# A graph network's carry blocks: one stage of their own, or five per cycle inside the gather stage

## The chip, the cores and the metric

One core of a Trainium2 chip. The time is microseconds of device time for one launch of the whole program. The engines are PE (TensorE matmul; PEld its weight load), DVE (VectorE), ACT (ScalarE), POOL (GpSimd) and SP (SyncE, which only issues DMAs here). A "q" behind an engine's name means its instruction queue. Times inside the execution are counted from the span's start.

## The reference

A graph of 12500 nodes with 64 features and 400000 edges sorted by their target `dst`, each with 32 edge features. Cut to what matters:

```python
# pass 0
all_feat = concat([x[dst], x[src], edge_attr, u])
msg = relu(all_feat @ W1 + b1)                    # per edge
agg = segment_sum(msg, dst, N)                    # per node
x   = layernorm(x + relu(concat([x, agg, u]) @ W2 + b2))
# passes 1 and 2
h   = x @ W + b
agg = segment_sum(h[src] + edge_attr @ We + be, dst, N) + h
h   = batchnorm(relu(agg) + bias)
# at the end: layernorm(x + h)
```

## The kernel before

**Tables.** The product of pass 0 is split: per node a row `a_tab` (the part of x[dst], with the constants) and a row `b_tab` (the part of x[src]). For an edge, `q_tab` gets 96 numbers: 64 of b_tab[src] plus edge_attr times its weights, and the 32 edge features. The message is relu(q + a_tab[dst]).

**Gather stage** (`tile_cycle` on every engine). 3125 tiles of 128 edges are taken in 625 steps of S = 5 tiles; two steps are a unit, 8 units (16 steps) a cycle, 39 cycles and one step more. Per step POOL gathers five times 128 rows of b_tab by index (L605), PE makes the edge products (L732, L733), DVE adds the two in place (L1199), and per unit SP stores the rows to q_tab (L461) and loads the indices and edge features for the unit three further on (L433, L435). Four unit buffers rotate. In cycles 1 to 37 the same steps also build the adjacency matrices of passes 1 and 2: per step DVE makes two pairs of one-hots (`make_hot`, L1208, before and after the addition), PE multiplies them in eight-matmul groups (`build_batches`, L749), ACT copies the results out (L978), and twice per cycle, at units 0 and 4, SP stores a pair of blocks to HBM (`store_pair`, L454, two DMAs of 3136 KB). The order is written out by hand, engine by engine; every engine and every issuing queue works in order and waits on semaphores. PE makes the product two steps ahead, when the addition two steps before that product has been made.

**Carry stage.** The sum over edges of a node in pass 0 goes by groups of WM = 16 edges. 25000 groups lie in MOB = 196 blocks of 128, one group per partition. For a node whose edges reach over several groups, each group's share for its last target is summed, and a running sum with restarts goes over all groups. Per block: SP loads a window (128 partitions of 16 x 96 numbers, 768 KB, L507), POOL gathers the target's a_tab rows (L631), DVE makes the sums (`window_sums`: L1245 adds the target, L1248 masks the edge features, L1250 relu and mask, three halvings L1255, and L1257). Per four blocks (MG = 49 groups), PE turns the sums (L794), DVE scans 512 columns with a continuation row that SP loads (`m_scan`, L1264, L1265; `load_cont`, L492), PE turns back (L802), ACT copies (L999) and SP stores to `m_carry` (L501). The stage begins behind the gather stage, its order by SP being: a_node (L484), the continuations, windows up to four ahead, and x (L510) behind the window of block 8.

**Node stage.** For each of 98 node blocks, a gathered window (L642) goes through the same `window_sums`, the gathered carry is added (L650, L1300 to L1302), PE makes the node product, and DVE the layernorm and the bf16 parts. Then passes 1 and 2 run as dense products with the stored adjacency blocks (L850).

## Time and profile before

| | us |
|---|---|
| median of 3 runs (8773.38 to 8776.85) | 8776.42 |
| the profiled execution, its own time | 8776.17 |
| its span, first to last instruction | 8773.8 |
| gather stage, cycles 1 to 37 | 3701.2 |
| carry stage | 1122.8 |
| from the first node sum to the end | 3290.9 |

The stage lengths are ends of stretches in the view by windows. A line of instructions reads: line, engine, operation, output<-inputs, count, then busy us in all and mean ns of one, then the idle time of that engine just before them and what ended it. A timeline row is start, duration, engine, line, operation, with the idle time before it in brackets. A wait is put down to what came last.

### The profile page before, as it was taken

The page shows a single profiled execution, that of the slowest core. Times are in us where ns is not written, and L with a number is a line of the kernel's source. Part 1 is how long each engine was busy: PE and PEld are TensorE (multiplying, and loading weights), DVE is VectorE, ACT ScalarE, POOL GpSimd, SP SyncE. Part 2 cuts the span into 40 slices and gives each one's busy share as a digit, 9 for nine tenths or more (in the row PEclk, how much of TensorE's full clock was granted, in tenths as well). Part 3 has the DMA queues.
Part 4 walks back from the last instruction along what each step waited for, and adds up shares of the span by engine and source line. Part 5 has one row for each costly group of instructions (what it writes and reads, how often), then busy time and mean ns, then how long its engine had stood idle before and what let it go on. Part 6 is the DMA issues. An engine that isn't in the chain of part 4 may idle for free.

```text
span 8773.8 us, 147402 instructions
## 1 busy us (share of the span) xinstructions
PE 5249.8 (60%) x52767; PEld 4214.7 (48%) x52767; DVE 4953.6 (56%) x6731; ACT 2067.5 (24%) x5133; POOL 3999.9 (46%) x3983
## 2 busy tenths in 40 slices
PE   2146666666666666666401011222999999999996
PEld 2023333333333333333200000112999999999996
DVE  2147777777777777777399999998001111001113
ACT  0025555555555555555200000000000000000001
POOL 3777777777777777777622222443001110001111
PEclk7555555555555555555555555555999999999998
DMA  4136766666666666676654444434999999999996
GB/s 112 42 97 211 236 217 222 233 212 232 221 219 234 214 229 224 212 240 214 201 170 164 167 167 165 141 131 140 365 379 363 381 382 350 383 378 368 383 381 259
DMA packets 933517, 2113.83 MB, mean 241 GB/s; under 512 B 661392, under 2 KB 732646, under 8 KB 838462
## 3 DMA queue, kind: packets, MB, share of 16 engines
q1 hardware_dynamic: 774072, 1844.89, 56.1%
q0 software_dynamic: 137664, 259.86, 11.4%
q10 hardware_dynamic: 21696, 8.08, 0.6%
q8 instruction: 38, 0.62, 0.0%
q14 instruction: 47, 0.39, 0.0%
HBM read 1457.70 MB, written 654.73 MB: 241 GB/s over the span
## 4 chain that ended last, share of the span: by engine, by line
PE 35%; DVE 25%; DMA 15%; issue 12%; POOL 10%; SPq 1%; DVEq 1%; ACTq 0%; ACT 0%; POOLq 0%
PE psum L850 23%; DMA arena<-b_tab,arena 9%; POOL arena L605 7%; DVE arena L1255 6%; PE psum L732 5%; DVE edge_area L1208 4%; DVE arena L1245 4%; PE psum L749 4%; DVE arena L1250 4%; DMA arena<-adj 3%; DVE arena L1199 3%; DVE arena L1248 2%; PE psum L733 2%; POOL arena L617 2%; DMA arena<-in_src_steps 1%
## 5 line engine op out<-in xcount | busy, mean ns | idle before, releaser
L605 POOL DMA_INDIRECT arena<-b_tab,arena x3125 | 2986.7, 956 | 952.1 <-issue 940.8
L1208 DVE TENSOR_TENSOR edge_area<-psum,arena 128x1024 bf16<-128x1024 f32 x2368 | 2485.0, 1091 | 714.1 <-PE psum L749 714.1
L850 PE MATMUL psum<-arena 128*128 128x192 bf16 x29008 | 2448.7, 246 | 32.9 <-DMA arena<-adj 24.7
L850 PEld LDWEIGHTS psum<-arena 128*128 128x128 bf16 x29008 | 2402.7, 98 | 41.8 <-issue 38.6
L978 ACT CAST arena<-psum 128x392 bf16<-128x392 f32 x4736 | 1906.1, 494 | 1820.9 <-PE psum L749 1770.3
L749 PE MATMUL psum<-edge_area 64*128 64x98 bf16 x18944 | 1468.1, 271 | 594.5 <-ACT arena L978 580.9
L732 PE MATMUL psum<-w_edge,arena 96*128 96x288 f32 x1250 | 809.1, 751 | 1108.3 <-DVE arena L1199 1107.5
L749 PEld LDWEIGHTS psum<-edge_area 64*128 64x128 bf16 x18944 | 923.6, 122 | 919.3 <-issue 919.3
L669 POOL DMA_INDIRECT arena<-a_carry,a_carried x196 | 185.0, 944 | 2409.2 <-DVE arena L1373 1374.0
L1339 DVE TENSOR_REDUCE arena<-psum 128x64 f32<-128x192 f32 x296 | 104.1, 352 | 1699.5 <-PE psum L850 1113.9
L732 PEld LDWEIGHTS psum<-w_edge,arena 96*128 96x128 f32 x1250 | 312.5, 311 | 1233.0 <-issue 1232.8
L631 POOL DMA_INDIRECT arena<-a_tab,m_target x196 | 282.0, 1439 | 812.9 <-DVE arena L1245 806.1
L733 PE MATMUL psum<-w_edge,arena 64*128 64x192 f32 x1250 | 626.7, 603 | 0.0
L1199 DVE TENSOR_TENSOR arena<-psum,arena 128x480 f32<-128x480 f32 x625 | 405.6, 649 | 365.8 <-DMA arena<-b_tab,arena 346.8
L1255 DVE TENSOR_TENSOR arena<-arena 128x768 f32<-128x768 f32 (+2 forms) x882 | 551.2, 625 | 51.3 <-DVE arena L1250 0.5
L733 PEld LDWEIGHTS psum<-w_edge,arena 64*128 64x128 f32 x1250 | 311.4, 309 | 471.3 <-issue 471.3
L1026 ACT COPY arena<-psum 98x256 f32<-98x256 f32 x98 | 36.5, 373 | 1624.7 <-PE psum L874 1624.7
L802 PE MATMUL psum<-ident,arena 96*128 96x96 f32 x196 | 44.1, 380 | 554.7 <-DVE arena L1265 554.7
L1245 DVE TENSOR_TENSOR arena<-arena 128x1024 f32<-128x1024 f32 x294 | 356.9, 1214 | 31.0 <-DMA arena<-q_tab 30.8
L1250 DVE SCALAR_TENSOR_TENSOR arena<-arena,mask_area 128x1024 f32<-128x1024 f32 x294 | 357.6, 1216 | 0.0
L794 PE MATMUL psum<-ident,arena 128*96 128x128 f32 x196 | 75.4, 435 | 466.8 <-DVE arena L1257 466.8
L999 ACT COPY arena<-psum 128x384 f32<-128x384 f32 x49 | 23.5, 479 | 1190.3 <-PE psum L802 1190.3
(241 smaller groups left out, 2357.1 us busy)
## 6 DMA issues: line engine op xcount, KB each, us to landing
arena<-adj SPq DMA_DIRECT2D x592, 1568.0 KB, 8.8
adj<-arena SPq DMA_DIRECT2D x148, 3136.0 KB
q_tab<-arena SPq DMA_DIRECT2D x312, 480.0 KB
arena<-q_tab SPq DMA_DIRECT2D x195, 768.0 KB, 6.2
arena<-in_edge_t_steps SPq DMA_DIRECT2D x312, 192.0 KB
arena<-b_tab,arena POOLq DMA_INDIRECT x3125
arena<-m_cont SPq DMA_DIRECT2D x49, 192.0 KB, 3.0
m_carry<-arena SPq DMA_DIRECT2D x49, 192.0 KB, 3.4
```

Of the source, the lines that this page charges most:

```text
L605: nc.gpsimd.indirect_dma_start(rows[:, us, k, S - 1 - s, :], None, b_tab[:, :], bass.IndirectOffsetOnAxis(ap=index[:, us, 1 - k, s:s + 1], ...
L631: nc.gpsimd.indirect_dma_start(a_w[:, b % 4, :], None, a_tab[:, :], bass.IndirectOffsetOnAxis(ap=m_target[:, b:b + 1], axis=0)).then_inc(a ...
L732: mm(psum[:, half, 2 * W0:5 * W0], eat[:, us, 1 - k, 0, :], w_edge[:, :], start=True, stop=True)
L733: mm(psum[:, half, 0:2 * W0], eat[0:2 * C, us, 1 - k, 1, :], w_edge[0:2 * C, W0:3 * W0], start=True, stop=True)\
L749: one = mm(psum[:, bank + h, e * NB:(e + 1) * NB], hot_lo[at, d, b * BATCH + e, :], hot_hi[at, d, b * BATCH + e, :], start=True, stop=True)
L850: one = mm(psum[:, h, 0:3 * F], ring[:, r, n, :], xs[l][:, k, :], start=(k == 0 and not own), stop=(k == NB - 1))
L978: copy(stage[:, h2, h, :, column:column + BATCH], psum[:, 2 + 2 * b + h, 0:BATCH * NB].rearrange("p (e n) -> p n e", n=NB)).then_inc(kept, 1)
L1199: V.tensor_tensor(of, psum[:, k, 0:S * W0], of, ALU.add).then_inc(added, 1)
L1208: one = V.tensor_tensor(to[:, d, :, :], over(lanes, [P, HOT, n], 1), over(code, [P, HOT, n], 2), ALU.is_equal)
L1245: V.tensor_tensor(it, it, over(target, [P, WM, F], 1), ALU.add).then_inc(targeted, 1)
L1250: V.scalar_tensor_tensor(it, it, 0.0, over(mask, [P, WM, F], 2), ALU.max, ALU.mult).then_inc(relued, 1)
L1255: link(V.tensor_tensor(win[:, u, 0:n, :], win[:, u, 0:n, :], win[:, u, n:2 * n, :], ALU.add))
```

## The change

The carry stage is taken apart. Each cycle of 16 steps takes five of the 196 blocks, one by one: the window load, target gather, sums, a single turn, a scan over 128 columns, a single turn back, the copy and the store each have a fixed place between the steps. In cycle c the blocks 5c to 5c+4 are begun; blocks 5c+3 and 5c+4 are summed in the cycle behind. On DVE the sums stand behind the second one-hots of steps 1, 4, 7, 10 and 13, the scans behind those of 3, 6, 9, 12 and 15. On SP the block's loads and stores stand at the end of a unit's issues, so at units 0 and 4 behind the adjacency pair. On POOL the target gathers stand behind units 2 to 6. Two windows alternate, one in the former `edge_cat` area; `m_sum`, `m_run`, `m_contb` and `m_back` are single and PSUM bank 7 is used for both turns. The last blocks (193 to 195) are done behind the last step. a_node is loaded behind them, and x behind a_node. The node stage's code is the same, but its first four window gathers wait for no sums.

```diff
+            q_windows = q_tab.rearrange("(w i) f -> w (i f)", i=WM)
+            units_of = ((0, 1), (1, 2, 3), (3, 4), (4, 5, 6), (6, 7))
+
+            def load_over(c, n):
+                b = c * MC + n
+                wait(sp, summed, b + (0 if n == 0 else -2 if n == 1 else -1))
+                for uu in units_of[n]:
+                    sp.wait_ge(q_out[uu % 4], (c * 2 + uu // 4) * 16 + 16)
+                sp.nop(nofuse=True)
+                sp.dma_start(over_win[n % 2].rearrange("p i f -> p (i f)"), q_windows[some(b * P, P), :])\
+                    .then_inc(over_win_in[n], 16)
+
+            def load_cont(b):
+                wait(sp, m_scanned, b)
+                sp.nop(nofuse=True)
+                sp.dma_start(m_contb, m_cont[some(b * P, P)].partition_broadcast(W0)).then_inc(m_contb_in, 16)
+
+            def store_carry(b):
+                sp.wait_ge(m_back_kept, b + 1)
+                sp.nop(nofuse=True)
+                sp.dma_start(m_carry[some(b * P, P), :], m_back).then_inc(m_carry_out, 16)
+
+            def over_unit(c, uu):
+                old = not (isinstance(c, int) and c == 0)
+                b = c * MC
+                if uu == 0 and old:
+                    load_over(c - 1, 4)
+                    store_carry(b - 3)
+                    load_cont(b - 2)
+                elif uu == 0:
+                    load_cont(0)
+                elif uu == 2:
+                    load_over(c, 0)
+                    if old:
+                        store_carry(b - 2)
+                        load_cont(b - 1)
+                elif uu == 3 and old:
+                    load_cont(b)
+                elif uu == 4:
+                    load_over(c, 1)
+                    if old:
+                        store_carry(b - 1)
+                elif uu == 5:
+                    load_over(c, 2)
+                    store_carry(b)
+                    load_cont(b + 1)
+                elif uu == 6:
+                    load_cont(b + 2)
+                elif uu == 7:
+                    load_over(c, 3)
+                    store_carry(b + 1)
...
+                    over_unit(c, uu)
+            sp.wait_ge(conts_out, 80)
...
+            b = CYCLES * MC
+            load_over(CYCLES - 1, 4)
+            store_carry(b - 3)
+            load_cont(b - 2)
+            store_carry(b - 2)
+            load_cont(b - 1)
+            sp.wait_ge(summed, b)
+            sp.wait_ge(q_out[us], 16 * len(range(us, UNITS, 4)))
+            sp.dma_start(over_win[0][0:MW - b * P, :, :].rearrange("p i f -> p (i f)"), q_windows[b * P:MW, :])\
+                .then_inc(over_win_in[0], 16)
+            store_carry(b - 1)
+            load_cont(b)
+            store_carry(b)
...
+            sp.wait_ge(summed, MOB)
+            sp.dma_start(xn[:, :, :], a["x"].rearrange("(b p) f -> p b f", p=P)).then_inc(xn_in, 16)
...
+            def gather_target(c, n):
+                pool.wait_ge(over_target_made, c + 1)
+                if not (isinstance(c, int) and c == 0):
+                    pool.wait_ge(targeted, c * MC + (n + 1 - MC))
+                pool.nop(nofuse=True)
+                nc.gpsimd.indirect_dma_start(
+                    a_w[:, n, :], None, a_tab[:, :],
+                    bass.IndirectOffsetOnAxis(ap=over_target[:, n:n + 1], axis=0)).then_inc(a_w_in[n], 16)
...
+                if 2 <= uu < 2 + MC:
+                    gather_target(0, uu - 2)
...
+            def over_turn(b):
+                pe.wait_ge(summed, b + 1)
+                wait(pe, m_back_kept, b)
+                pe.nop(nofuse=True)
+                nc.tensor.transpose(psum[0:W0, 7, 0:P], m_sum, ident[:, :]).then_inc(m_turned, 1)
+
+            def over_back(b):
+                pe.wait_ge(m_scanned, b + 1)
+                pe.nop(nofuse=True)
+                nc.tensor.transpose(psum[:, 7, 256:256 + W0], m_run, ident[0:W0, 0:W0]).then_inc(m_backed, 1)
+
+            def over_step(c, j):
+                b = c * MC
+                if not (isinstance(c, int) and c == 0):
+                    if j == 0:
+                        over_back(b - 3)
+                    elif j in (2, 5):
+                        over_turn(b - 2 + j // 5)
+                    elif j in (4, 7):
+                        over_back(b - 2 + j // 7)
+                if j in (8, 11, 14):
+                    over_turn(b + (j - 8) // 3)
+                elif j in (10, 13):
+                    over_back(b + (j - 10) // 3)
...
+            def over_keep(b):
+                act.wait_ge(m_backed, b + 1)
+                if not (isinstance(b, int) and b == 0):
+                    act.wait_ge(m_carry_out, b * 16)
+                copy(m_back, psum[:, 7, 256:256 + W0]).then_inc(m_back_kept, 1)
+
+            def over_step(c, j):
+                b = c * MC
+                if not (isinstance(c, int) and c == 0):
+                    if j == 0:
+                        over_keep(b - 3)
+                    elif j in (4, 7):
+                        over_keep(b - 2 + j // 7)
+                if j in (10, 13):
+                    over_keep(b + (j - 10) // 3)
...
+            def window_sums(k, it, mask, target, to):
+                of, ea = it[:, :, 0:F], it[:, :, F:W0]
+                V.tensor_tensor(of, of, over(target, [P, WM, F], 1), ALU.add).then_inc(targeted, 1)
+                V.tensor_tensor(ea, ea, over(mask, [P, WM, C], 2), ALU.mult).then_inc(masked, 1)
+                dve.wait_ge(targeted, k + 1)
+                V.scalar_tensor_tensor(of, of, 0.0, over(mask, [P, WM, F], 2), ALU.max, ALU.mult).then_inc(relued, 1)
+                dve.wait_ge(masked, k + 1)
+                dve.wait_ge(relued, k + 1)
+                for d, n in enumerate((WM // 2, WM // 4, WM // 8)):
+                    V.tensor_tensor(it[:, 0:n, :], it[:, 0:n, :], it[:, n:2 * n, :], ALU.add).then_inc(halved, 1)
+                    dve.wait_ge(halved, k * 3 + (d + 1))
+                V.tensor_tensor(to, it[:, 0, :], it[:, 1, :], ALU.add).then_inc(summed, 1)
+
+            def over_target_of(c, n):
+                if not (isinstance(c, int) and c == 0):
+                    dve.wait_ge(a_w_in[MC - 1], c * 16)
+                V.tensor_copy(over_target[:, 0:n], m_target[:, some(c * MC, n)]).then_inc(over_target_made, 1)
+
+            def over_sums(c, n):
+                b = c * MC + n
+                dve.wait_ge(over_win_in[n], c * 16 + 16)
+                dve.wait_ge(a_w_in[n], c * 16 + 16)
+                wait(dve, m_turned, b)
+                window_sums(b, over_win[n % 2], m_mask[:, some(b, 1), :].rearrange("p o i -> p (o i)"), a_w[:, n, :], m_sum)
+
+            def over_scan(b):
+                dve.wait_ge(m_turned, b + 1)
+                dve.wait_ge(m_contb_in, b * 16 + 16)
+                if not (isinstance(b, int) and b == 0):
+                    dve.wait_ge(m_backed, b)
+                    V.tensor_copy(carry[:, :], m_run[:, P - 1:P]).then_inc(carried_on, 1)
+                    dve.wait_ge(carried_on, b)
+                V.tensor_tensor_scan(m_run, m_contb, psum[0:W0, 7, 0:P], carry[:, 0:1], ALU.mult, ALU.add)\
+                    .then_inc(m_scanned, 1)
+
+            def over_step(c, j):
+                b = c * MC
+                old = not (isinstance(c, int) and c == 0)
+                if j == 1:
+                    if old:
+                        over_sums(c - 1, 3)
+                    over_target_of(c, MC)
+                elif j in (3, 6) and old:
+                    over_scan(b - 2 + j // 6)
+                elif j == 4 and old:
+                    over_sums(c - 1, 4)
+                elif j in (7, 10, 13):
+                    over_sums(c, (j - 7) // 3)
+                elif j in (9, 12, 15):
+                    over_scan(b + (j - 9) // 3)
...
+            over_target_of(CYCLES, 1)
+            for n in (3, 4):
+                over_sums(CYCLES - 1, n)
+                over_scan(CYCLES * MC - MC + n)
+            over_sums(CYCLES, 0)
+            over_scan(CYCLES * MC)
```

## Rows read from the trace of the kernel before

**Rows 1.** The page: busy us and share of the span of each engine.
```profile
PE 5249.8 (60%) x52767; PEld 4214.7 (48%) x52767; DVE 4953.6 (56%) x6731; ACT 2067.5 (24%) x5133; POOL 3999.9 (46%) x3983
```

**Rows 2.** Busy time by stretch; first the stretch's ends and its length.
```profile
563.30:4264.50 3701.20, 2314.01 (x21283) 1430.72 (x21284) 2778.15 (x2958) 1902.89 (x4728) 2798.39 (x2964) 0.50 0.67 221
...
4360.30:5483.10 1122.80, 109.52 (x392) 59.46 (x392) 1047.87 (x1474) 23.47 (x49) 287.83 (x199) 0.50 0.49 168
```

**Rows 3.** Instructions by line: gather stage, then one of the whole page.
```profile
L605 POOL DMA_INDIRECT arena<-b_tab,arena x2964 | 2799.0, 944 | 903.1 <-issue 891.8 <-DMA arena<-in_src_steps 11.3
...
L1208 DVE TENSOR_TENSOR edge_area<-psum,arena 128x1024 bf16<-128x1024 f32 x1183 | 1441.5, 1219 | 714.1 <-PE psum L749 714.1
...
L1199 DVE TENSOR_TENSOR arena<-psum,arena 128x480 f32<-128x480 f32 x593 | 384.7, 649 | 212.5 <-DMA arena<-b_tab,arena 212.0
...
L794 PE MATMUL psum<-ident,arena 128*96 128x128 f32 x196 | 75.4, 435 | 466.8 <-DVE arena L1257 466.8
```

**Rows 4.** Timeline of one step of the gather stage, DVE and PE.
```profile
2000.97 0.65 DVE L1199 TENSOR_TENSOR arena<-psum,arena 128x480 f32<-128x480 f32 x1
...
2001.53 2.09 DVE L1208 TENSOR_TENSOR edge_area<-psum,arena 128x1024 bf16<-128x1024 f32 x2
...
2004.80 2.10 DVE L1208 TENSOR_TENSOR edge_area<-psum,arena 128x1024 bf16<-128x1024 f32 x2 [1.18 <-PE psum L749]
...
2006.83 0.65 DVE L1199 TENSOR_TENSOR arena<-psum,arena 128x480 f32<-128x480 f32 x1
...
2007.72 1.30 PE L732 MATMUL psum<-w_edge,arena 96*128 96x288 f32 x2 [1.05 <-DVE arena L1199]
```

**Rows 5.** Timeline at unit 4 of a later cycle: the addition, then SP's issues.
```profile
2024.53 0.65 DVE L1199 TENSOR_TENSOR arena<-psum,arena 128x480 f32<-128x480 f32 x1
...
2027.96 0.85 SPq L454 DMA_DIRECT2D adj<-arena  x2
...
2037.56 0.38 SPq L461 DMA_DIRECT2D q_tab<-arena  x1
2038.25 7.65 SPq L433 DMA_DIRECT2D arena<-in_src_steps  x1
```

**Rows 6.** DMA view: 2038 to 2046 us, 2046 to 2048.5 us, 4379 to 4384 us.
```profile
q1 hardware_dynamic: 130, 3.01, 93.2%
...
q1 hardware_dynamic: 1170, 0.43, 62.9%
...
DMA packets 377, 1.65 MB, mean 331 GB/s; under 512 B 40, under 2 KB 40, under 8 KB 377
```

**Rows 7.** Timeline of a carry block in the carry stage, DVE and POOL.
```profile
5439.23 1.22 DVE L1245 TENSOR_TENSOR arena<-arena 128x1024 f32<-128x1024 f32 x1
5440.36 0.68 DVE L1248 TENSOR_TENSOR arena<-arena,mask_area 128x512 f32<-128x512 f32 x1
5440.71 1.15 POOL L631 DMA_INDIRECT arena<-a_tab,m_target  x1 [4.06 <-DVE arena L1245]
5440.97 1.22 DVE L1250 SCALAR_TENSOR_TENSOR arena<-arena,mask_area 128x1024 f32<-128x1024 f32 x1
...
5444.44 0.14 DVE L1264 COPY carry<-arena 96x1 f32<-96x1 f32 x1
5444.62 1.27 DVE L1265 TENSOR_TENSOR_SCAN arena<-arena,carry,psum 96x512 f32<-96x512 f32 x1
```

**Rows 8.** Timeline around the start of the carry stage, SP and DVE.
```profile
4361.57 0.81 SPq L484 DMA_DIRECT2D arena<-a_tab  x1
4363.59 13.69 SPq L492 DMA_DIRECT2D arena<-m_cont  x2
...
4383.87 1.23 DVE L1245 TENSOR_TENSOR arena<-arena 128x1024 f32<-128x1024 f32 x1 [22.96 <-DMA arena<-q_tab]
```

**Rows 9.** Window loads of line L507: time from issue to landing.
```profile
DMA to landing us min/median/max: 4.0/6.2/21.6
```

More of the change, by code:

```diff
@@ L169, in build @@
         hot_hi = edge_area(2 * HOT * P * 2, (2, HOT, NB), bf16)
+        a_w = arena(161952, (MC, F))
+        over_target = arena(161952 + MC * F * 4, (MC,), i32)
+        over_win = [edge_area(2 * HOT * (P + NB) * 2, (WM, W0)), over_area(0, (WM, W0))]
+        over_at = WM * W0 * 4
+        m_contb = over_area(over_at, (P,), fp32, W0)
+        m_run = over_area(over_at + P * 4, (P,), fp32, W0)
+        m_sum = over_area(over_at + 2 * P * 4, (W0,))
+        m_back = over_area(over_at + 2 * P * 4 + W0 * 4, (W0,))
+        before, shift, wrap = (over_area(n * P * 4, (P,)) for n in range(3))
         win_lo = arena(0, (AB, WA), i32)
@@ L289, in build @@
         m_back_kept = sem("m_back_kept")
-        m_carry_out = [sem(f"m_carry_out{h}") for h in range(2)]
+        m_carry_out = sem("m_carry_out")
         m_carry_in_s = [sem(f"m_carry_came{h}") for h in range(2)]
@@ L623, in _ @@
                         gather_step(c, uu, k)
+                    if 2 <= uu < 2 + MC:
+                        gather_target(c, uu - 2)
             gather_step(CYCLES, 0, 0)
+            gather_target(CYCLES, 0)
             for h in range(2):
-                pool.wait_ge(a_out[h], 16 * NG // 2)
                 pool.wait_ge(adj_out[h], 32 * BUILD)
-            for b in range(MOB):
-                wait(pool, targeted, b - 3)
-                nc.gpsimd.indirect_dma_start(
-                    a_w[:, b % 4, :], None, a_tab[:, :],
-                    bass.IndirectOffsetOnAxis(ap=m_target[:, b:b + 1], axis=0)).then_inc(a_w_in[b % 4], 16)
             q_windows = q_tab.rearrange("(w i) f -> w (i f)", i=WM)
@@ L639, in gather_window @@
             def gather_window(b):
-                u = (MOB + b) % 4
-                pool.wait_ge(summed, MOB + b - 3)
+                u = b % 4
+                wait(pool, summed, MOB + b - 3 if b >= 4 else 0)
                 nc.gpsimd.indirect_dma_start(
@@ L655, in _ @@
                 gather_window(b)
-            for h in range(2):
-                pool.wait_ge(m_carry_out[h], 16 * len(range(h, MG, 2)))
+            pool.wait_ge(m_carry_out, 16 * MOB)
             for b in range(NB):
@@ L993, in _ @@
                 keep_cycle(c)
-            for g in range(MG):
-                act.wait_ge(m_backed, g + 1)
-                if g >= 2:
-                    act.wait_ge(m_carry_out[g % 2], 16 * (g // 2))
-                copy(m_back[:, g % 2, :, :].rearrange("p b f -> p (b f)"), psum[:, 2 + g % 2, 0:4 * W0]).then_inc(m_back_kept, 1)
+            keep_cycle(CYCLES - 1, False)
+            for b in range(MOB - 4, MOB):
+                over_keep(b)
             def root(g):
```

123 lines of the change are left out of this document (24 added, 99 removed).

## The prediction, made before the change was run

> **What bounds the kernel now.** I read the busy line of the page first: no engine is full over the span (PE 60%, DVE 56%, POOL 46%) [rows 1], so the bound differs by stage. Cutting the span by stage shows the two that matter here [rows 2]: the gather stage, cycles 1 to 37, takes 3701.2 us, so 3701.2 / 37 = 100.03 us per cycle, with DVE busy 2778 and POOL 2798; the carry stage, 1122.8 us, has DVE busy 1047.9 and the rest nearly idle. The carry stage is DVE-bound.
>
> The rows by line say what paces the gather stage [rows 3]. POOL never waits: a gather (L605) takes 0.944 us and is followed by 0.30 of issue, (2799.0 + 903.1) / 2964 = 1.249 us each, and 80 of them make 99.9 us, the cycle. DVE waits 212 us for gathers and 714 us for PE's building matmuls (L749). So POOL sets the pace by a little. The timeline of one step shows what DVE and PE would need alone [rows 4]: additions start at 2000.97 and 2006.83, 5.86 us apart. In that, DVE ends its second pair of one-hots 2.65 us after the addition starts (2001.53 + 2.09), waits 1.18 for PE, and begins the next addition 2.03 after beginning the next pair. Alone, this chain makes 16 x 5.86 = 93.8 us per cycle, 6 less than POOL.
>
> **What the change takes away.** The carry stage ends at 5483.1 and begins behind the last addition at 4360.3: 1122.8 us [rows 2]. What comes back is the tail. Three blocks (193, 194, 195) remain behind the last step, each a sum of 5.21 us, a turn, a scan, a turn back, a store and a load of the next continuation on SP, partly in a row: I take 24 us, between 16 (three sums alone) and 40. Then SP loads a_node and, only now, x (which was loaded under the carry blocks), 3136 KB each. The row for a_node [rows 8]: issued at 4361.57, and SP can get nothing else through until 4363.59 + 13.69 = 4377.28, so 15.7 us. Two are 31.4, with issue and completion 34. DVE waits for both, where the end of the old stage waited for neither. Net: 1122.8 - 24 - 34 = 1064.8 us saved. The memsets and the first four window gathers lie under that wait.
>
> **What it adds to a cycle on DVE.** A block's sum is 5.21 us from start to the next instruction (5439.23 to 5444.44) [rows 7]; the carry copy 0.14 and a scan of 512 columns 1.27, so one of 128 about 0.3. Each item stands behind the second one-hots of its step, where DVE then idles 1.18 us. A scan with its copy (0.5) fits into this, at no cost; its cover is that idle. A sum does not: the step becomes 2.65 + 5.21 + 2.03 = 9.89, that is 4.03 more, and five make 20.2. The copy of the targets adds 0.2 (nearest row the 0.14 copy). DVE-PE cycle: 93.8 + 20.2 + 0.2 = 114.2 us. Register work for the moving addresses has no row for these instructions; I take nothing, and up to 0.5 us per block for the range. The split of each group of four into single transposes costs PE 0.44 us for a turn [rows 3] and, with fewer columns, no more for one back; before its next product PE idles 1.05 [rows 4]. ACT's copies of 96 columns fit in the half of the stage in which it is idle [rows 2]. PE and ACT: nothing, unless what they wait for is late.
>
> **POOL.** Five target gathers: 5 x 1.25 = 6.2, cycle 106.2. Beside the sums a gather was 1.15 long instead of 0.94 [rows 7]; about 21 meet one, 4 us. 110.6 is below 114.2, so POOL is no longer the bound. Its new waits (targets copied, block targeted) let it run one to two units ahead of DVE, enough. The Trainium skill, "SBUF — State Buffer", section "SBUF: two separate sides", says that DVE and GpSimd hold a shared port exclusively for a whole instruction, in some cases also with two SBUF inputs. By that, POOL would stand for the 26 us of sums in each cycle. The trace speaks against it here: the gather at 5440.71 began inside L1248 and ended at 5441.86, before L1250 did (5442.19) [rows 7].
>
> **SP's queue, the step that decides.** At unit 4 SP issues the index and edge loads, the adjacency pair, and only then the window of block 1, which DVE wants one step later. The addition of step 9 starts at 2024.53, the pair is issued at 2027.96 [rows 5]. What comes behind it on the queue stands: the q_tab store issued at 2037.56 has no packets between 2038 and 2046 (the queue moved 130 packets of 3.01 MB, some 23 KB each), and 1170 small ones right afterwards [rows 6]; SP's next index load hung until 2045.90 [rows 5]. Two stores of 3136 KB so hold the queue until about 2046.5, 22.0 us from the addition. The window is 768 KB; the queue moved 1.65 MB in 5 us with windows [rows 6], so 2.4, and with 4.0 from issue to landing at the least [rows 9] some 1.6 go to completion. It lands at 22.0 + 2.4 + 1.6 = 26.0. DVE asks for it at 5.86 + 2.65 = 8.5. **It stands 17.5 us per cycle** (15.5 if the load needs 2 less, 19 if the gathers that follow crowd it). Behind DVE stand PE (its next product needs the next addition) and ACT; POOL fills the unit buffers that are loaded and then stands too.
>
> At unit 0 the same happens with another victim. Behind the pair come window 4, the carry's store and the continuation for the scan at step 3, which lands at 26.4 from the addition of step 1. DVE is there after 2.65 + 5.21 + 0.2 + 2.03 = 10.1, a step 5.86, and 2.65: 18.6. It stands 7.8, of which the idle not needed any more gives back 0.7: 7.1 us. The other loads have 8 us or more and no pair ahead of them: nothing, at most 3 us for each of three. SP's waits at these places (sums, stores landed) are met by then, but the index loads of the next unit are held; POOL is two units ahead.
>
> **Sum.** Cycle: 114.2 + 17.5 + 7.1 = 138.8, or 38.8 more than 100.03. 37 x 38.8 = 1435, less 7 for cycle 1, which has no pair at unit 0. Cycles 0 and 38 build nothing and are held by POOL: 6 us for five gathers. 8776.2 + 1435 - 7 + 6 - 1064.8 = 9145. The profiled execution (8776.17, span 8773.8) is within 0.3 us of the median of 8776.42.
>
> **Rivals.** (A) *The queue does not reach DVE, which alone is the bound.* If windows get through within 8.5 us, a cycle is 114.2 and the time 8776 + 524 + 6 - 1065 = 8241, much faster. For it: DVE sums fill exactly the idle that the stage has. Against it: the store without packets [rows 6]. It decides as soon as both waits together are under 14.4 us, since the saving of 1065 - 6 + 7 pays 28.8 us in each of 37 cycles. (B) *A part of the waits*, 10 to 16 us, because with POOL ahead the pair drains quicker: 8600 to 8850, either sign. (C) *POOL held by DVE's sums* and no queue wait: 106.2 + 26 = 132.2, 37 x 32.2 = 1191, time 8908. It is by that rule of the skill; the rows give it little. (D) *More loads late*: 3 us at three more places, 9 per cycle, 333 more, 9478.
>
> **Chances.** Forecast 0.74, with its own bounds 9050 (waits 22, nothing else) to 9340 (register work 2.5, waits 27.5, tail 40); A 0.08; B 0.05; C 0.02; D 0.11. The range 8930 to 9410 leaves out A, most of B and the end of D. A measurement here tells 0.2% (18 us) from no change. Faster 0.11 (A and part of B), same 0.01, slower 0.88.
>
> **What would show it.** In the profile after: the carry stage gone, with under 70 us between the last addition and the first node sum; adjacency pairs 69 us apart on average instead of 50; DVE's longest waits before the add of targets (window, about 17 us, once per cycle) and before the scan (about 8, once), none on gathers; POOL idle 30 us per cycle where it never was; block sums 5.2 us. Wrong is the forecast if cycles are below 129 us: then the queue did not hold, or the window came before the pair was out. If DVE waits for L605's gathers, POOL's part was wrong.

## The result and the profile after

The changed kernel takes 9218.11 us (median of 8 runs, 9213.75 to 9221.4) where the kernel before takes 8774.25: ratio 1.0505, 95% interval 1.0494 to 1.0516. It is slower by 444 us; the forecast was 9145.

The same code stands at other lines now. DVE: the addition L1278, the one-hots L1287, a block's sums L1292, L1293, L1295 (before: L1245, L1248, L1250), L1299 (the halvings) and L1301, carry copy and scan L1320 and L1322. POOL: the gathers of b_tab L660, of the targets L647. SP: index load L438, pair L459, window L471, continuation row L477, q_tab store L518. PE: the edge products L785 and L786, the building L802, the turn L823. In the experiments they are shifted by a few lines.

The page after, first its busy times, then the share of the chain that ended last, then one group of DVE (busy, mean ns, idle before and what ended it), then landing times of three DMAs:

```profile
PE 5281.5 (57%) x52767; PEld 4223.8 (46%) x52767; DVE 4992.1 (54%) x7065; ACT 2075.2 (23%) x5280; POOL 4155.3 (45%) x3983
...
PE psum L913 22%; DMA over_area<-m_cont 10%; DMA over_area<-q_tab 9%; DVE edge_area L1287 7%; DMA arena<-adj 3%; PE psum L785 3%; DVE arena L1278 3%; DVE edge_area L1299 2%; PE psum L802 2%; DVE arena L1299 2%; POOL arena L674 2%; DVE edge_area L1295 1%; DVE edge_area L1292 1%; SPq L440 1%; PE psum L786 1%
...
L1292 DVE TENSOR_TENSOR over_area<-over_area,arena 128x1024 f32<-128x1024 f32 x78 | 95.0, 1218 | 653.6 <-DMA over_area<-q_tab 653.6
...
adj<-arena SPq DMA_DIRECT2D x148, 3136.0 KB, 15.3
...
edge_area<-q_tab SPq DMA_DIRECT2D x117, 768.0 KB, 6.2
...
over_area<-q_tab SPq DMA_DIRECT2D x78, 768.0 KB, 21.3
```

The busy lines hardly differ from those of before [rows 1], POOL's by most (155.4 us more, see the last section): the work is the same, the idle time is not. Two transfers that held next to nothing of the chain before (28 us of 8774 for windows, nothing for the continuation row), now hold 9% and 10% of it. The landing times have to be read with care, as the trace has them for only a part of the loads, and the medians mix blocks. One by one, the window of block 1 (`over_area`, issued at unit 4) lands after about 21.3 us and that of block 4 (`edge_area`, issued at unit 0) after about 21.2, both behind a pair; that of block 2 (`edge_area`, unit 5) lands after 4.5 to 6.3. For blocks 0 and 3 the cycles' rows have no time. Block 4's window is as late as block 1's, but DVE wants it only at step 4, so nobody waits for it.

By stretch (same columns as [rows 2]): cycles 1 to 37, cycle 38, and from the last addition on:

```profile
577.20:5767.60 5190.40, 2447.14 (x21665) 1495.10 (x21666) 3800.95 (x4661) 1932.52 (x4913) 3219.77 (x3157) 0.50 0.58 191
5767.60:5869.00 101.40, 37.18 (x92) 17.14 (x88) 38.23 (x63) 4.41 (x13) 74.85 (x71) 0.50 0.65 203
```

A cycle is 5190.4 / 37 = 140.28 us instead of 100.03. DVE is busy 3801 of 5190, so neither it nor POOL (3220) is full. The account from span to span:

| stretch | before | after | difference |
|---|---|---|---|
| to the start of cycle 1 | 563.3 | 577.2 | +13.9 |
| cycles 1 to 37 | 3701.2 | 5190.4 | +1489.2 |
| cycle 38 and the last step | 95.8 | 101.4 | +5.6 |
| from the last addition to the first node sum | 1122.8 | 61.5 | -1061.3 |
| the rest | 3290.7 | 3286.5 | -4.2 |

In all +443.2, the spans differ by 442.9. So the change saves what it should, and loses 1489 in the cycles. Who waits there (waits of cycles 1 to 37, us in total, times, longest):

```profile
POOL arena L660 <- DMA arena<-in_src_steps: 913.4, 73, 20.7
DVE over_area L1292 <- DMA over_area<-q_tab: 646.8, 37, 18.5
...
ACT over_area L1052 <- DMA m_carry<-over_area: 517.1, 37, 15.6
...
DVE carry L1320 <- DMA over_area<-m_cont: 377.0, 105, 9.4
DVE edge_area L1287 <- PE psum L802: 317.3, 302, 1.3
...
DVE arena L1278 <- DMA arena<-b_tab,arena: 0.3, 1, 0.3
```

DVE waits once per cycle for the window, 646.8 / 37 = 17.5 us, and for continuation rows 377.0 / 37 = 10.2, while its 212 us of waits for gathers [rows 3] are gone. POOL, which stood 0.3 us per cycle for index loads before, stands about 25 now. ACT's wait for the landed carry store lies beside DVE's: step 10 below is longer by DVE's own wait and no more.

The timeline of one cycle shows both places. Step 9's addition, SP at unit 4, the wait, and the addition of step 11:

```profile
3314.28 0.65 DVE L1278 TENSOR_TENSOR arena<-psum,arena 128x480 f32<-128x480 f32 x1
...
3317.72 0.85 SPq L459 DMA_DIRECT2D adj<-arena  x2
3318.92 0.99 SPq L471 DMA_DIRECT2D over_area<-q_tab  x1
...
3320.13 0.65 DVE L1278 TENSOR_TENSOR arena<-psum,arena 128x480 f32<-128x480 f32 x1
...
3340.34 1.23 DVE L1292 TENSOR_TENSOR over_area<-over_area,arena 128x1024 f32<-128x1024 f32 x1 [17.55 <-DMA over_area<-q_tab]
...
3347.64 0.65 DVE L1278 TENSOR_TENSOR arena<-psum,arena 128x480 f32<-128x480 f32 x1
...
3414.67 0.15 DVE L1320 COPY carry<-over_area 96x1 f32<-96x1 f32 x1 [8.31 <-DMA over_area<-m_cont]
```

The window is there 3340.34 - 3314.28 = 26.1 us behind step 9's addition; 26.0 was the forecast. The last row is the scan of step 3 in the next cycle. The gaps between the starts of the additions, as medians over cycles 2 to 37 taken from the rows of that line (before L1199; cycle 1 has no pair at unit 0 and took 132.8 us, so the mean over all is the 140.3 above), give a table that also serves for the experiments. "Step 10" is from the addition of step 10 to that of step 11:

| kernel | cycle | step 3 | step 10 | step 12 |
|---|---|---|---|---|
| before | 100.0 | 8.32 | 5.94 | 5.87 |
| changed | 140.5 | 13.83 | 27.35 | 6.16 |
| e1_window_first | 129.7 | 14.16 | 10.77 | 11.72 |
| e2_unit0_first | 132.6 | 5.86 | 27.53 | 6.07 |
| e3_both_first | 122.3 | 5.86 | 10.72 | 12.51 |
| e4_pair_on_act | 124.0 | 7.04 | 17.73 | 5.90 |
| e5_cont_before_pair | 116.5 | 5.86 | 10.64 | 5.86 |
| e6_no_halving | 111.3 | 6.62 | 9.21 | 5.87 |
| e8_pair_split | 123.7 | 5.86 | 18.67 | 5.94 |
| e9_all_and_split | 115.5 | 5.86 | 10.59 | 5.86 |
| e10_sums_in_two | 114.2 | 5.87 | 10.50 | 5.86 |
| e11_no_target_gathers | 108.3 | 5.86 | 7.89 | 5.86 |
| e12_act_quarters | 128.6 | 5.86 | 16.71 | 5.87 |

### The profile page after: what moved, and what is told of

Its sections match the earlier page's. It is cut to its first block, busy times and chain, and to the rows that moved or that the text cites. A ratio compares the mean times of both kernels' runs of the same rounds, so it can differ in the third digit from the quotient of the medians.

```text
span 9216.7 us, 152710 instructions
## 1 busy us (share of the span) xinstructions
PE 5281.5 (57%) x52767; PEld 4223.8 (46%) x52767; DVE 4992.1 (54%) x7065; ACT 2075.2 (23%) x5280; POOL 4155.3 (45%) x3983
## 4 chain that ended last, share of the span: by engine, by line
PE 30%; DVE 25%; DMA 24%; issue 11%; SPq 5%; POOL 4%; DVEq 2%; ACT 0%; ACTq 0%; POOLq 0%
PE psum L913 22%; DMA over_area<-m_cont 10%; DMA over_area<-q_tab 9%; DVE edge_area L1287 7%; DMA arena<-adj 3%; PE psum L785 3%; DVE arena L1278 3%; DVE edge_area L1299 2%; PE psum L802 2%; DVE arena L1299 2%; POOL arena L674 2%; DVE edge_area L1295 1%; DVE edge_area L1292 1%; SPq L440 1%; PE psum L786 1%
## 5 line engine op out<-in xcount | busy, mean ns | idle before, releaser
L660 POOL DMA_INDIRECT arena<-b_tab,arena x3125 | 3239.7, 1037 | 1886.5 <-issue 971.4
L1287 DVE TENSOR_TENSOR edge_area<-psum,arena 128x1024 bf16<-128x1024 f32 x2368 | 2482.0, 1089 | 318.8 <-PE psum L802 317.3
L785 PE MATMUL psum<-w_edge,arena 96*128 96x288 f32 x1250 | 809.7, 751 | 2476.4 <-DVE arena L1278 2476.3
L802 PE MATMUL psum<-edge_area 64*128 64x98 bf16 x18944 | 1466.2, 272 | 595.9 <-ACT arena L1041 584.8
L785 PEld LDWEIGHTS psum<-w_edge,arena 96*128 96x128 f32 x1250 | 313.4, 311 | 2614.2 <-issue 2614.0
L802 PEld LDWEIGHTS psum<-edge_area 64*128 64x128 bf16 x18944 | 925.5, 122 | 919.1 <-issue 919.1
L786 PE MATMUL psum<-w_edge,arena 64*128 64x192 f32 x1250 | 627.5, 604 | 0.0
L786 PEld LDWEIGHTS psum<-w_edge,arena 64*128 64x128 f32 x1250 | 311.6, 309 | 472.3 <-issue 472.3
L1292 DVE TENSOR_TENSOR over_area<-over_area,arena 128x1024 f32<-128x1024 f32 x78 | 95.0, 1218 | 653.6 <-DMA over_area<-q_tab 653.6
L1278 DVE TENSOR_TENSOR arena<-psum,arena 128x480 f32<-128x480 f32 x625 | 403.4, 646 | 58.3 <-DMA arena<-b_tab,arena 50.1
L878 PE MATMUL psum<-ident,arena 128*64 128x128 f32 x98 | 23.8, 421 | 492.2 <-DVE arena L1401 492.2
L696 POOL DMA_INDIRECT arena<-q_tab,m_window x98 | 154.2, 1573 | 335.8 <-DVE arena L1301 330.5
L1320 DVE COPY carry<-over_area 96x1 f32<-96x1 f32 x195 | 28.5, 146 | 420.2 <-DMA over_area<-m_cont 378.5
L647 POOL DMA_INDIRECT arena<-a_tab,arena x196 | 185.9, 948 | 140.7 <-DVE arena L1306 92.2
## 6 DMA issues: line engine op xcount, KB each, us to landing
over_area<-q_tab SPq DMA_DIRECT2D x78, 768.0 KB, 21.3
```

Of the source, the lines that this page charges most:

```text
L647: nc.gpsimd.indirect_dma_start(a_w[:, n, :], None, a_tab[:, :], bass.IndirectOffsetOnAxis(ap=over_target[:, n:n + 1], axis=0)).then_inc(a_ ...
L660: nc.gpsimd.indirect_dma_start(rows[:, us, k, S - 1 - s, :], None, b_tab[:, :], bass.IndirectOffsetOnAxis(ap=index[:, us, 1 - k, s:s + 1], ...
L785: mm(psum[:, half, 2 * W0:5 * W0], eat[:, us, 1 - k, 0, :], w_edge[:, :], start=True, stop=True)
L786: mm(psum[:, half, 0:2 * W0], eat[0:2 * C, us, 1 - k, 1, :], w_edge[0:2 * C, W0:3 * W0], start=True, stop=True)\
L802: one = mm(psum[:, bank + h, e * NB:(e + 1) * NB], hot_lo[at, d, b * BATCH + e, :], hot_hi[at, d, b * BATCH + e, :], start=True, stop=True)
L1278: V.tensor_tensor(of, psum[:, k, 0:S * W0], of, ALU.add).then_inc(added, 1)
```

## The experiments

The theory: the adjacency pair, 6.4 MB in two stores, holds SP's queue for 17 us, and what is issued behind it is late by that. The rivals: the DMA engines are full whatever the order; the late loads are slow by themselves; POOL has become the bound. All kernels start from the changed one. Ratios are to the kernel before in the same series.

**e1_window_first.**

```diff
+                    if uu == 4:
+                        over_unit(c, uu)
                     if uu == 4 and build_now:
                         store_pair(c * 2 - 2, 0)
                     if uu == 0 and built_before:
                         store_pair(c * 2 - 3, 1)
-                    over_unit(c, uu)
+                    if uu != 4:
+                        over_unit(c, uu)
```

> Only at unit 4, SP issues the window, the carry's store and what else belongs to the blocks before the adjacency pair. Theory (the pair holds SP's queue in order): DVE's wait of 17.55 us for the window of block 1 goes, step 10 falls from 27.35 to 9.9 us, the cycle from 140.3 to about 122.8, the time to 9218 - 37 x 17.5 = 8570. Rival (DMA engines are simply full around this point, whatever the order): the wait shrinks by a few us at most, time above 9050. Rival (POOL comes next at about 118 per cycle) says the same 8570, since 122.8 is above it.

8813.34 us, ratio 1.0044 (1.0028 to 1.0061). The wait for the window is gone (34.6 us in the whole run), step 10 is 10.8; so far the theory holds. But the cycle fell by 10.8 and not 17.5, and the time is 243 us above the expected 8570: step 12, whose scan needs a row that is issued at unit 5, rose from 6.2 to 11.7. DVE's waits in one cycle (timeline):

```profile
3329.79 0.15 DVE L1323 COPY carry<-over_area 96x1 f32<-96x1 f32 x1 [9.15 <-DMA over_area<-m_cont]
...
3379.19 1.23 DVE L1295 TENSOR_TENSOR over_area<-over_area,arena 128x1024 f32<-128x1024 f32 x1 [0.59 <-DMA over_area<-q_tab]
...
3401.37 0.15 DVE L1323 COPY carry<-over_area 96x1 f32<-96x1 f32 x1 [6.32 <-DMA over_area<-m_cont]
```

As long as DVE stood for the window, unit 5 came after the pair was out. Without that stand the next load behind the pair is the victim.

**e2_unit0_first.** The same edit with `uu == 0` for `uu == 4`.

> Only at unit 0, the blocks' issues stand before the pair. Theory: the scan's wait of 8.3 us at step 3 goes, step 3 falls from 13.8 to 5.9, the cycle to 132.3, the time to 9218 - 36 x 8.0 = 8930. Rival (the continuation row, a broadcast of 512 bytes to 96 partitions, is slow by itself): the wait stays and the time is above 9150.

8935.24 us, ratio 1.0183 (1.0166 to 1.02), 5 us from the expected 8930. Step 3 is 5.86. Here nothing else is late: the next load for a block comes at unit 2, over 30 us behind unit 0.

**e3_both_first.**

```diff
+                    over_unit(c, uu)
                     if uu == 4 and build_now:
                         store_pair(c * 2 - 2, 0)
                     if uu == 0 and built_before:
                         store_pair(c * 2 - 3, 1)
-                    over_unit(c, uu)
```

> Both places. Theory with DVE as the next bound: cycle 140.3 - 17.5 - 8.0 = 114.8, time 9218 - 647 - 288 = 8283. Theory with POOL as the next bound: 85 gathers at 1.25 = 106.2, and five times per cycle a gather that takes 3 to 3.8 us instead of 0.94 where it meets the sums, some 12 us: cycle 118, time about 8400, and DVE waits for gathers again. The queue theory falls if it is above 8800.

8547.63 us, ratio 0.9744 (0.9728 to 0.976): faster than both kernels by order of issue alone, and still 265 us above the expected 8283. POOL is not the reason. Its rows from 1500 to 4200 us (count, busy, mean ns, idle):

```profile
L660 POOL DMA_INDIRECT arena<-b_tab,arena x1768 | 1801.3, 1019 | 732.4 <-issue 525.5 <-DMA arena<-in_src_steps 206.9
```

It stands 206.9 us for indices. What is left is step 12, at 12.5.

**e4_pair_on_act.** `store_pair` moves to ACT, behind the copies of steps 7 and 15 of the cycle:

```diff
             def keep_cycle(c, build_now=True):
                 for j in range(CYCLE):
                     if build_now:
                         keep_batches(c, j)
+                        if j == 7:
+                            store_pair(c * 2 - 2, 0)
+                        if j == 15:
+                            store_pair(c * 2 - 1, 1)
```

> The pair is issued by ACT, behind the copies that fill it, on ACT's own DMA queue; SP's order is otherwise that of the changed kernel. Theory (the order within SP's queue is what holds the window): the window shares the DMA engines with the pair and lands in 6 to 12 us instead of 21, DVE waits 0 to 4 us, cycle 114 to 120, time 8280 to 8480. Rival (the engines' bandwidth is what holds it): the window still lands after 18 us or more and the time stays above 9000.

8629.19 us, ratio 0.9834 (0.9817 to 0.985). Between the two: the wait for the window is 7.84 us. The timeline shows that its reason isn't the one that I had given:

```profile
3362.27 0.84 ACTq L1063 DMA_DIRECT2D adj<-arena  x2
...
3371.29 0.65 DVE L1284 TENSOR_TENSOR arena<-psum,arena 128x480 f32<-128x480 f32 x1
...
3372.11 0.41 SPq L518 DMA_DIRECT2D q_tab<-arena  x1
3372.72 7.15 SPq L438 DMA_DIRECT2D arena<-in_src_steps  x1
...
3382.22 0.35 SPq L471 DMA_DIRECT2D over_area<-q_tab  x1
```

The window, once issued at 3382.22, was used at 3387.64. It was late because SP hung for 7.15 us at the index load, with the pair no longer on its queue. The DMA view of 3373 to 3380 us (queue, packets, MB, share) has ACT's queue (q10) beside SP's (q1):

```profile
q10 hardware_dynamic: 101, 2.41, 93.6%
...
q1 hardware_dynamic: 50, 0.02, 1.0%
```

SP's q_tab store got 50 packets of 384 bytes out, all of them in the last 4 of these 7 us, where ACT's queue has 54; just after the pair, in 2 us, SP's queue moved 842. So the packets of the two queues alternate, and next to 24 KB packets small ones stand almost as long as behind them. The gain of e4 is then probably for the most part that ACT issues the pair 9.0 us before the addition of step 9, where SP issues it 3.4 us after it. Neither the theory (only the order within SP's queue) nor the rival (nothing helps) is right as stated.

**e5_cont_before_pair.** e3, and in `over_unit`:

```diff
                 elif uu == 4:
                     load_over(c, 1)
                     if old:
                         store_carry(b - 1)
+                    load_cont(b + 1)
                 elif uu == 5:
                     load_over(c, 2)
                     store_carry(b)
-                    load_cont(b + 1)
```

> As e3_both_first, and the continuation row for the scan of step 12 is loaded at unit 4 before the pair instead of at unit 5 behind it. Theory (after the reordering the pair, still 17 us long, holds this row: e3's step 12 is 12.5 us instead of 6.2): step 12 falls to about 6, the cycle from 122.3 to 116, the time to 8548 - 37 x 6.4 = 8311. Rival (POOL is the bound of e3, and the row only seems late because everything is): cycle and time unchanged within 20 us.

8346.3 us, ratio 0.9513 (0.9497 to 0.9529). It is 35 us above the expected 8311. Step 12 is 5.86 and the cycle 5.7 shorter than e3's; a wait of about 1 us for the window of step 13 appeared in its place (28.2 us in 29 cycles). The rival falls: one small row, moved by one unit, is worth 201 us.

**e6_no_halving.** e5, and the loop of three halvings in `window_sums` is skipped for the carry blocks.

```diff
-            def window_sums(k, it, mask, target, to):
+            def window_sums(k, it, mask, target, to, halve=True):
...
-                for d, n in enumerate((WM // 2, WM // 4, WM // 8)):
+                if halve:
+                    for d, n in enumerate((WM // 2, WM // 4, WM // 8)):
...
-                window_sums(b, over_win[n % 2], m_mask[:, some(b, 1), :].rearrange("p o i -> p (o i)"), a_w[:, n, :], m_sum)
+                window_sums(b, over_win[n % 2], m_mask[:, some(b, 1), :].rearrange("p o i -> p (o i)"), a_w[:, n, :], m_sum, False)
```

> As e5_cont_before_pair; in the carry blocks the three halving sums (L1299, 1.95 us per block) are left out, so the carries are sums of two rows instead of sixteen. If DVE's chain is the bound, all of it lies on the path: 5 x 1.95 = 9.8 per cycle, 37 x 9.8 = 361 less than e5. If POOL is (85 gathers at 1.25 = 106, and the ones that meet sums longer), the cycle falls by under 3 us, about 100 in all.

8162.13 us, ratio 0.9303 (0.9287 to 0.9318): 184 less than e5, between the two. The steps with sums fell by 2.0 us each (step 4 from 9.86 to 7.90, step 7 from 9.94 to 7.92), as DVE's chain would have it. But steps 3 and 11 rose, with waits for gathers, and POOL hardly stood for anything (4.6 us from 1500 to 4900 us):

```profile
L660 POOL DMA_INDIRECT arena<-b_tab,arena x2371 | 2397.3, 1011 | 722.8 <-issue 718.3 <-DMA arena<-in_src_steps 4.6
```

(2397.3 + 722.8) / 2371 = 1.316 us each, and 85 make 111.9, about the cycle of 111.3. So e5 is bound by DVE's chain at 116.5, and POOL's own 111 to 112 stands 5 us below.

**e7_tail_loads.** e5, with a_node loaded in cycle 38 behind unit 3, and x by ACT's queue:

```diff
+                    if uu == 3 and isinstance(c, int) and c == CYCLES - 1:
...
+                        sp.dma_start(a_node[:, :, :], a_tab.rearrange("(b p) f -> p b f", p=P)).then_inc(a_node_in, 16)
...
+                if b == MOB - 3:
+                    for u in range(4):
+                        act.wait_ge(q_out[u], 16 * len(range(u, UNITS, 4)))
+                    act.dma_start(xn[:, 0:92, :], a["x"].rearrange("(b p) f -> p b f", p=P)[:, 0:92, :]).then_inc(xn_in, 16)
```

> As e5_cont_before_pair; a_node is loaded in cycle 38 behind unit 3 instead of behind the last carry block, and 92 of x's 98 blocks by ACT's queue behind block 193. Theory: DVE's wait of 32.7 us before the first node sum is the two loads, 13.7 us each on the queue, and goes to under 5: 28 us less than e5. Rival (the wait hides the node stage's first gathers of carries and windows, which come next): under 10 us less.

8322.23 us, ratio 0.9486 (0.9471 to 0.9502), 24 less than e5. From the last addition to the first node sum it takes 5032.60 - 4997.77 = 34.8 us (starts in the timeline) instead of e5's 5056.97 - 4994.52 = 62.4; the wait right before that sum fell from 33.1 to 4.0. DVE waits 4.4 for a continuation row that now shares the engines with x.

**e8_pair_split.** The changed kernel; the first matrix of each pair stays at units 4 and 0, the second goes behind the blocks' issues of units 6 and 2:

```diff
                     if uu == 4 and build_now:
-                        store_pair(c * 2 - 2, 0)
+                        store_one(c * 2 - 2, 0, 0)
                     if uu == 0 and built_before:
-                        store_pair(c * 2 - 3, 1)
+                        store_one(c * 2 - 3, 1, 0)
                     over_unit(c, uu)
+                    if uu == 6 and build_now:
+                        store_one(c * 2 - 2, 0, 1)
+                    if uu == 2 and built_before:
+                        store_one(c * 2 - 3, 1, 1)
```

> The changed kernel's order at units 0 and 4, but the pair is split: one matrix of 3136 KB stays there, the other is stored two units later, behind the blocks' issues. If the time that the pair holds the queue goes by its size (17 us for two), both waits shrink by 8.6 us: the window's from 17.5 to 9, the scan's from 8.3 to nothing, cycle 140.3 - 16.9 = 123.4 with nothing new late, time 9218 - 37 x 8.6 - 36 x 8.3 = 8601. If the wait is a fixed cost of a load behind a store, it stays within 3 us of 17.5.

8603.54 us, ratio 0.9803 (0.9787 to 0.982), the expected 8601. In one cycle the wait for the window is 8.83 us, and step 3 is 5.86:

```profile
3385.72 1.23 DVE L1295 TENSOR_TENSOR over_area<-over_area,arena 128x1024 f32<-128x1024 f32 x1 [8.83 <-DMA over_area<-q_tab]
```

The wait goes by the bytes ahead of the load; a load behind a store has no fixed cost of that size. This run measures the term on which the forecast rested.

**e9_all_and_split.** e7 with the two stores placed as in e8, behind the blocks' issues.

> As e7_tail_loads, with the pair's second matrix stored two units later. What is left of the queue's waits in e5 (0.8 us before the window of step 10, 1.0 before that of step 13) and the late index loads should go: cycle 116.6 to 114.8, time 8322 - 67 = 8255. If those waits have another cause, 8322.

8270.29 us, ratio 0.9427 (0.9411 to 0.9442), 52 less than e7 and 15 above the expected 8255. Cycle 115.5, where 114.8 was expected: the wait before step 13's window and POOL's waits for index loads are gone (11.2 us in all from 1500 to 4700 us), but 0.6 us before the window of step 10 stay, and 1.0 before the continuation row of step 6.

**e10_sums_in_two.** e9; the sums are cut behind the relu:

```diff
-                    over_sums(c - 1, 3)
+                    over_front(c - 1, 3)
...
+                elif j in (2, 5) and old:
+                    over_back_sums(c - 1, 3 + j // 5)
...
                 elif j in (7, 10, 13):
-                    over_sums(c, (j - 7) // 3)
+                    over_front(c, (j - 7) // 3)
+                elif j in (8, 11, 14):
+                    over_back_sums(c, (j - 8) // 3)
```

> As e9_all_and_split, and DVE makes each block's sums in two parts, target, mask and relu behind one step's one-hots, the halvings and the last sum behind the next step's. Theory (a step has 1.18 us of DVE idle, which a sum of 5.2 us uses once and two parts use twice): 5 x 1.17 = 5.9 us per cycle, to 109; POOL, which in e6 held the cycle at 111.3, stops it there. So a cycle of 111 to 112, time 8255 - 37 x 3.3 = 8133 to 8170, with DVE waiting for gathers. Rival (what one part gains is lost by the turn and the next window, which come a step later): no gain, 8255 or more.

8238.15 us, ratio 0.939 (0.9375 to 0.9406), the fastest with the whole computation, 537 below the kernel before in its series (8775.61) and 980 below the changed one, but above the expected 8133 to 8170. The steps show the gain on DVE (7.46 and 6.79 us, 14.25 for two, instead of 9.9 + 5.86 = 15.8), but POOL takes most of it back (1500 to 4700 us):

```profile
L660 POOL DMA_INDIRECT arena<-b_tab,arena x2242 | 2329.0, 1039 | 683.4 <-issue 676.6 <-DMA arena<-in_src_steps 6.7
L647 POOL DMA_INDIRECT arena<-a_tab,arena x140 | 147.2, 1052 | 42.7 <-issue 41.4 <-DMA arena<-in_src_steps 1.2
```

It has no waits and 1.344 and 1.356 us per gather; 80 and 5 of them are 114.3, the cycle. A gather costs more here than in e6 (1.316), so the 111 to 112 that I had taken from there was too low.

**e11_no_target_gathers.** e10, `gather_target` returns at once for every cycle but the first, and DVE's waits for its rows ask for the first ones only.

> As e10_sums_in_two; POOL gathers the target rows only in cycle 0, and all later carry blocks add those old rows (190 of the 196 target gathers and the right targets are left out). If POOL holds e10's cycle of 114.1 (80 gathers at 1.344 and 5 at 1.356 in its rows are 114.3), the cycle falls by 5 x 1.35 = 6.8 to POOL's 107.5 or stops at DVE's own 109 to 110: 37 x 4.5 = 160 us less, near 8075. If DVE or the queue holds it, it stays within 20 us of 8238.

8008.04 us, ratio 0.9131 (0.9115 to 0.9146): 230 less, more than the expected 160. Cycle 108.3, and again POOL: (2467.1 + 717.2) / 2353 = 1.353 us, times 80 = 108.3.

```profile
L662 POOL DMA_INDIRECT arena<-b_tab,arena x2353 | 2467.1, 1048 | 717.2 <-issue 708.9 <-DMA arena<-in_src_steps 8.2
```

So DVE's own chain is below 108.3, shorter than the 109 that I had worked out, though not by much: DVE waited for gathers only 0.6 us per cycle, so it would need about 107.7 alone.

**e12_act_quarters.** e4 with each matrix in four stores of 25, 25, 25 and 23 node blocks.

```diff
-                    act.dma_start(adj[of][some(q, 1), :, :].rearrange("k p n -> (k p) n"),
+                    for part in range(4):
+                        at = slice(part * 25 * P, min(NB, (part + 1) * 25) * P)
+                        act.dma_start(adj[of][some(q, 1), :, at].rearrange("k p n -> (k p) n"),
...
```

> As e4_pair_on_act, with each matrix of the pair stored by four DMAs of a quarter of its columns, so in packets of about 6 KB instead of 25. In e4 the pair left SP's queue for ACT's, yet SP's index load still hung 7.15 us and SP's queue moved 50 packets in 7 us beside 101 packets of the pair. Theory (an engine that has two queues takes one packet of each in turn, so SP's 384-byte packets wait for a 25 KB packet each): with packets a quarter as long SP's get through four times as often, the hang falls to 2 us or less, the window's wait from 7.8 to 0 to 3 us, cycle 124 to 116 to 119, time 8350 to 8470. Rival (SP is held by the number of stores open or by the engines' total load): hang and time stay, 8610 to 8650.

8790.77 us beside 8782.74 for the kernel before, ratio 1.0009 (0.9999 to 1.0019): 162 slower than e4, a miss. The rate part of the theory holds (DMA view of 3094.5 to 3098.5 us): 232 packets of the pair and 221 of SP's in 4 us, nearly one to one, and 55 of SP's per us where e4 had 12.5 while its store ran (50 in 4 us): packets a quarter as long, 4.4 times as many.

```profile
q10 hardware_dynamic: 232, 1.32, 82.5%
...
q1 hardware_dynamic: 221, 0.08, 7.6%
```

It didn't help: SP's index load still hung 6.57 us, until the pair was out. A likely reason is that a unit's store has 1280 such packets, which take 23 us at that rate; the rival, that SP is held by open stores or by the engines' load, is not excluded for the hang. The new loss is on ACT, whose eight issues took 7.8 us in which it copied nothing; PE and DVE then waited for its copies. It costs most behind the pair at the end of the cycle, where DVE stood 6.0 us per cycle for PE, and PE for ACT: step 1 took 16.1 us instead of e4's 10.0. The rows from unit 4:

```profile
3080.28 7.80 ACTq L1065 DMA_DIRECT2D adj<-arena  x8
...
3088.19 0.24 ACT L1048 COPY over_area<-psum 128x96 f32<-128x96 f32 x1 [8.08 <-issue]
...
3090.72 6.57 SPq L438 DMA_DIRECT2D arena<-in_src_steps  x1
```

## Why the prediction was right

Direction, mechanism and range were right; the time is 73 us above the forecast. By its own steps:

- **Window behind the pair**: 17.5 us forecast, 17.5 measured; e1 removed it and e8 halved it. Shown.
- **Scan of step 3**: a wait of 7.8 forecast, of which 0.7 come back, 7.1 net. Measured as medians: a wait of 8.6 (the row shown has 8.3), of which 0.6 come back, since DVE's wait for PE behind it falls away; step 3 lost 13.83 - 5.86 = 8.0. e2 removed it.
- **Sums on DVE's path**: 9.89 per step forecast, 9.91 to 10.0 measured, the scans' steps at 5.86 to 6.2. Register work cost nothing that can be seen. At steps 6 and 12 DVE waits about 1.0 for the continuation row, of which 0.6 come back, where "nothing, at most 3" was taken.
- **Cycle**: 138.8 forecast, 140.5 measured in the median; step 3 has 0.9 of the difference, steps 6 and 12 have 0.7. Cycles 1 to 37 together: 1435 - 7 = 1428 forecast, 1489 measured, which is 61 of the 73.
- **Cycles 0 and 38**: 6 us forecast for both, 13.9 + 5.6 measured, 13 of the 73. The step counted five target gathers once, where each of the two cycles makes five; and it left out there what the sums do to POOL. The fifth gather of cycle 1's first step ends at 573.19 instead of 561.80, so POOL alone is 11.4 us later: five more gathers of 1.25, and a few held by DVE, of which two took 3.8 and 3.6 us. DVE's wait of 25.9 us for PE's turn of block 0, which stands behind the turning of all codes, looks worse than it is: the kernel before stood 15.5 us at the same place, and it leaves at most 2.5 us.
- **POOL**: 110.6 us per cycle was too low. Its mean gather in the cycles was 1.025 instead of 0.944, so (1.025 - 0.944) x 80 = 6.5 us per cycle where 4 were taken, and far from the 26 of rival C. e6 and e10 give 1.316 and 1.344 us each with issue, so 112 to 114 with 85. The forecast of the changed kernel did not hang on it, but that of what lies below would have: rival A, 8241 with the windows through in time, took DVE as the bound. e5 to e10 show that world: 8346 with the order alone, 8238 with everything.
- **Tail**: 58 forecast, 61.5 measured; 26.4 of it up to the end of the last scan, where 24 were taken.

Two sums of the forecast are slightly off, with no effect on it: the waits break even at 28.8 - 14.2 = 14.6 us per cycle and not at 14.4, and the terms of the upper bound make 9361 and not 9340.

What the forecast did not see is how the queue is shared. It reasoned from SP's queue alone; e4 and e12 show that the engines take packets of different queues in turn, so another queue is no way out while the pair's packets are out. It also took each victim by itself; e1 and e3 show that with one wait removed, the next load behind the same store becomes the late one. Not settled is how much of e4's gain is the earlier issue: no run issued the pair from SP at that time.

## What to carry to other kernels

Work moved into a stage with idle engines brings its transfers along, and their place in the order of issue decides more than the engines' idle time does: here the same work was 5% slower behind 6.4 MB of stores and 2.6% faster ahead of it. Before interleaving, list for each new load what is issued before it and how many bytes that is; then, with the first wait gone, do it again for the next load. A large store is best cut into parts that fit between the small transfers that somebody waits for (e8, e9), as long as the engine that issues them has time for it: eight issues held ACT for 7.8 us in e12. A wide piece of work is best cut so that each part uses an idle gap of its own; in e10 that shortened DVE's steps by 1.5 us per block.

## What the runs showed of the hardware

Gathers issued by POOL are held by DVE's sums, longer than the one row before had told. In the changed kernel most of POOL's L660 take 0.944 us, but 95 take over 1.5 (median 3.04, longest 3.77). One of them, with DVE's instructions:

```profile
3301.05 1.21 DVE L1292 TENSOR_TENSOR edge_area<-edge_area,arena 128x1024 f32<-128x1024 f32 x1
3302.18 0.68 DVE L1293 TENSOR_TENSOR edge_area<-edge_area,mask_area 128x512 f32<-128x512 f32 x1
3302.79 1.22 DVE L1295 SCALAR_TENSOR_TENSOR edge_area<-edge_area,mask_area 128x1024 f32<-128x1024 f32 x1
...
3301.78 3.05 POOL L660 DMA_INDIRECT arena<-b_tab,arena  x1 [0.30 <-issue]
```

It begins in L1292 and ends at 3304.83, 0.82 us behind the end of L1295. Another block of the same cycle, and one of the carry stage of the kernel before:

```profile
3390.42 1.21 DVE L1292 TENSOR_TENSOR over_area<-over_area,arena 128x1024 f32<-128x1024 f32 x1
3391.23 1.22 POOL L660 DMA_INDIRECT arena<-b_tab,arena  x1 [0.30 <-issue]
3392.16 1.22 DVE L1295 SCALAR_TENSOR_TENSOR over_area<-over_area,mask_area 128x1024 f32<-128x1024 f32 x1
3392.76 1.43 POOL L660 DMA_INDIRECT arena<-b_tab,arena  x1 [0.30 <-issue]
...
5446.93 0.68 DVE L1248 TENSOR_TENSOR arena<-arena,mask_area 128x512 f32<-128x512 f32 x1
5447.28 2.29 POOL L631 DMA_INDIRECT arena<-a_tab,m_target  x1 [5.42 <-DVE arena L1245]
5447.53 1.22 DVE L1250 SCALAR_TENSOR_TENSOR arena<-arena,mask_area 128x1024 f32<-128x1024 f32 x1
```

Here the first gather ends at 3392.45, 0.82 behind the end of L1292 alone, and the second 0.81 behind that of L1295. Between 600 and 5800 us, 148 gathers began in an L1292: 92 of them end 0.81 to 0.82 behind the end of the L1295 that follows (2.6 to 3.8 us each), 55 end 0.8 behind the end of the L1292 (0.95 to 1.9 us), and one, at its very end, took 0.94. The 57 that began in an L1295 take 1.43 and end 0.82 behind it. What decides between the first and the third instruction is not known; all 92 are at sums in `edge_area`, while at those in `over_area` all 37 held ones waited for the first alone. Gathers that begin in the one-hots (L1287, one input in PSUM) or in the halvings take 0.94.

The row on which the forecast rested fits this too: the gather at 5440.71 began in L1248 and ended at 5441.86, 0.82 behind the end of L1248 (5441.04) [rows 7]. It was held, but by that one instruction. In the block after it, shown above, the gather begins at the same point and takes 2.29, until 0.82 behind L1250. Of the carry stage's 196 target gathers 138 did the first and 45 the second. All this is nearer to the exclusive port of the Trainium skill ("SBUF — State Buffer", section "SBUF: two separate sides") than my reading in the forecast, which a gather with 1.15 us had misled.
